# Attention and mixture of experts on one core: the copy of a head's output one tile later, and the projections of a slot in one chunk of 512 columns

**Profile.** One profiled execution on the slowest core, in us unless ns is written; L12 is line 12 of the kernel. 1 busy time (PEld: TensorE's weight loads), 2 busy tenths in 40 slices (PEclk: granted clock), 3 DMA queues, 4 the chain that ended last, 5 costly groups with the idle time before them and its releaser, 6 DMA issues. The chain is left out here.

```text
span 2749.5 us, 62330 instructions
## 1 busy us (share of the span) xinstructions
PE 2467.2 (90%) x19745; PEld 1528.5 (56%) x19747; DVE 1906.6 (69%) x2969; ACT 1644.6 (60%) x3394; POOL 637.8 (23%) x890
## 2 busy tenths in 40 slices
PE   7999999999999999999999997848879999999675
PEld 4344344344344444443443335638779999999665
DVE  5788888888888888888888864874334444444676
ACT  3677777777777777777777764523224444444333
POOL 1011212212112113103101003517720000001776
PEclk7799999999999999999999987979989999999888
DMA  4444544545445444444445425835622222222554
GB/s 97 80 89 76 106 76 86 95 73 91 93 75 90 92 73 94 90 77 91 75 73 93 82 48 178 264 111 200 208 97 72 72 69 72 71 70 88 152 164 139
DMA packets 209376, 278.03 MB, mean 101 GB/s; under 512 B 45752, under 2 KB 174104, under 8 KB 209184
## 3 DMA queue, kind: packets, MB, share of 16 engines
q1 hardware_dynamic: 196896, 241.94, 39.2%
q0 software_dynamic: 12288, 33.57, 3.8%
HBM read 91.79 MB, written 81.79 MB: 63 GB/s over the span
## 5 line engine op out<-in xcount | busy, mean ns | idle before, releaser
L421 DVE TENSOR_REDUCE rmax<-ps_rows 128x1 f32<-128x1024 f32 x1024 | 1253.5, 1225 | 263.8 <-PE ps_rows L489 248.4
L385 ACT ACTIVATE probs<-ps_cols 128x512 f32<-128x512 f32 x2048 | 1097.8, 598 | 170.1 <-PE ps_cols L503 100.6
L503 PE MATMUL ps_cols<-q_r,k_r 50*128 50x512 f32 x2048 | 802.0, 461 | 74.0 <-ACT probs L385 70.9
L489 PE MATMUL ps_rows<-k_r,q_r 48*128 48x512 f32 x2048 | 795.1, 459 | 4.1 <-DVE rmax L421 4.0
L514 PE MATMUL ps_o<-probs,v_st 128*32 128x256 f32 x8192 | 668.7, 399 | 0.0
L503 PEld LDWEIGHTS ps_cols<-q_r,k_r 50*128 50x128 f32 x2048 | 320.2, 188 | 491.7 <-ACT probs L385 356.4
L514 PEld LDWEIGHTS ps_o<-probs,v_st 128*32 128x32 f32 x8192 | 162.9, 109 | 367.1 <-ACT probs L385 224.0
L489 PEld LDWEIGHTS ps_rows<-k_r,q_r 48*128 48x128 f32 x2048 | 317.8, 188 | 20.4 <-DVE rmax L421 18.5
L299 POOL TENSOR_TENSOR mparts<-rmax,zeros 128x8 fp32r<-128x8 f32 x128 | 26.0, 203 | 1304.1 <-DVE rmax L421 1304.1
L1016 POOL DMA_INDIRECT ff_y_in<-rows_out,ff_to x128 | 127.3, 995 | 558.6 <-issue 558.3
L1295 DVE TENSOR_TENSOR ff_hT_lo<-ff_ps_h,ff_hT_hi 128x384 fp32r<-128x384 f32 x200 | 111.3, 557 | 175.1 <-ACT ff_hT_hi L1097 174.7
(11 more groups left out here) (189 smaller groups left out, 3452.7 us busy)
## 6 DMA issues: line engine op xcount, KB each, us to landing
q_r<-parts SPq DMA_DIRECT2D x768, 64.0 KB, 2.4
k_r<-parts SPq DMA_DIRECT2D x768, 64.0 KB, 2.5
rows_in<-zeros SPq DMA_DIRECT2D x136, 128.0 KB, 2.3
ff_u_in<-rows_in SPq DMA_DIRECT2D x136, 128.0 KB, 2.0
rows_out<-ff_sums SPq DMA_DIRECT2D x136, 128.0 KB, 1.9
ctx_d<-ctx_sb SPq DMA_DIRECT2D x8, 1024.0 KB, 4.7
ff_c_in<-ctx_d SPq DMA_DIRECT2D x64, 128.0 KB, 2.9
ff_x_in<-in_x SPq DMA_DIRECT2D x64, 128.0 KB, 2.8
```

Of the source, the lines that this page charges most:

```text
L385: nc.scalar.activation(probs[:, g % PROBS, j * MM_N:(j + 1) * MM_N], ps_cols[i % BANKS][:, :], ACT.Exp, scale=SCALE).then_inc(exp_done, 1)
L421: nc.vector.tensor_reduce(rmax[:, n % 2, qt:qt + 1], ps_rows[i % 2][:, :], AX.X, ALU.max).then_inc(rows_free, 1)
L489: mm = pe.matmul(ps_rows[i % 2][:, j * MM_N:(j + 1) * MM_N], q_r[HIGH_ROWS:HIGH_ROWS + KS, n % RING, qt * P:(qt + 1) * P], k_r[HIGH_ROWS:H ...
L503: pe.matmul(ps_cols[i % BANKS][:, :], k_r[0:KM, n % RING, kt * P:(kt + 1) * P], q_r[0:KM, n % RING, j * MM_N:(j + 1) * MM_N], start=True, ...
```

**Timings so far.**

- time, median of three runs: 2731.15 us (2725.33 to 2734.69)
- the profiled execution: time, span: 2751.58 us, 2749.5 us
- its granted TensorE clock, mean: 0.953
- PE busy: 2467.2 us, 90% of the span
- DVE busy: 1906.6 us, 69%
- ACT busy: 1644.6 us, 60%
- DVE row maximum (L421): x1024, 1225 ns each
- ACT exponential (L385): x2048, 598 ns each
- load of q_r, issue to landing: 2.4 us

**Task.**

```python
def _L0_attn_ref(x, qkv_w, qkv_b, out_w, out_b):
    B, S, _ = x.shape                                  # 8, 1024
    qkv = x @ qkv_w.T + qkv_b
    q, k, v = jnp.split(qkv, 3, axis=-1)
    q = q.reshape(B, S, NUM_HEADS, HEAD_DIM).transpose(0, 2, 1, 3)   # 16 heads of 16
    ...
    scores = jnp.einsum('bhqd,bhkd->bhqk', q, k) / np.sqrt(HEAD_DIM).astype(np.float32)
    attn = jax.nn.softmax(scores, axis=-1)
    context = jnp.einsum('bhqk,bhkd->bhqd', attn, v)
    context = context.transpose(0, 2, 1, 3).reshape(B, S, D_MODEL)
    return context @ out_w.T + out_b

x = _layernorm(x + _L0_attn_ref(x, ...), axis=-1)
x = _layernorm(x + _L0_ffn_ref(x, ...), axis=-1)
```

**Modification.** The copy of a head's output stands behind the exponentials of the next head's second tile instead of its first. A chunk has 512 columns instead of 256: for q and k 512 tokens of one tile of 128 outputs, for v two token tiles of 256 outputs. A slot (head) then has one chunk, in the misc turn after the third tile, and the second misc turn is gone; the same products are made in the same heads. The semaphore counts follow.

```diff
-    CH = 2 * P
+    CH = MM_N
...
-    N_CHUNKS = 24
-
-
-    def chunk_of(n, which):
+    N_CHUNKS = 12
+
+
+    def chunk_of(n):
         b, h = n // NH, n % NH
         if b + 1 >= B or h < 4:
             return None
-        c = 2 * (h - 4) + which
+        c = h - 4
+        if c < 4:
+            return ("qk", c // 2, c % 2, c)
         if c < 8:
-            return ("qk", c // 4, c % 4, c)
-        if c < 16:
-            return ("v", 0, c - 8, c)
-        return ("qk", 2 + (c - 16) // 4, c % 4, c)
...
+            return ("v", 0, c - 4, c)
+        return ("qk", 2 + (c - 8) // 2, c % 2, c)
...
             if kt == 2:
                 turns.append(("misc", n + 1 if n + 1 < HEADS else None, n - 1 if n else None,
-                              (n, 0) if chunk_of(n, 0) else None))
-            if kt == 5 and chunk_of(n, 1):
-                turns.append(("misc", None, None, (n, 1)))
+                              n if chunk_of(n) else None))
...
-                    nc.scalar.activation(v_sb[:, b % 2, c, :], bank, ACT.Copy).then_inc(pj_ev, 1)
+                    nc.scalar.activation(v_sb[:, b % 2, 2 * c:2 * c + 2, :],
+                                         bank.rearrange("p (t d) -> p t d", t=2), ACT.Copy).then_inc(pj_ev, 1)
...
-                    if kt == 0 and n:
+                    if kt == 1 and n:
                         evac_o(n - 1)
-                    if kt == 3 and chunk_of(n, 0):
-                        evac_chunk(n, 0)
-                    if kt == 6 and chunk_of(n, 1):
-                        evac_chunk(n, 1)
+                    if kt == 3 and chunk_of(n):
+                        evac_chunk(n)
...
                     if kind == "qk":
                         mm = qk_product(chunk_bank(i), TILES[o], slice(c * CH, (c + 1) * CH))
                     else:
-                        mm = v_product(chunk_bank(i), c)
+                        for t in range(2):
+                            mm = v_product(chunk_bank(i)[:, t * D:(t + 1) * D], 2 * c + t)
                     mm.then_inc(pj_done, 1)
...
-                if kt == 2 or kt == 5 and chunk_of(n, 1):
+                if kt == 2:
                     misc(next(order))
```

More of the change, by code:

```diff
@@ L59, in chunk_of, with chunk_no @@
             return None
-        c = 2 * (h - 4) + which
+        c = h - 4
+        if c < 4:
+            return ("qk", c // 2, c % 2, c)
         if c < 8:
-            return ("qk", c // 4, c % 4, c)
-        if c < 16:
-            return ("v", 0, c - 8, c)
-        return ("qk", 2 + (c - 16) // 4, c % 4, c)
-    def chunk_no(n, which):
-        return N_FIRST + N_CHUNKS * (n // NH) + chunk_of(n, which)[3]
+            return ("v", 0, c - 4, c)
+        return ("qk", 2 + (c - 8) // 2, c % 2, c)
+    def chunk_no(n):
+        return N_FIRST + N_CHUNKS * (n // NH) + chunk_of(n)[3]
     turns = [("rows", 0, qt) for qt in range(NT)]
@@ L274, in split_tile @@
                 n = 8 * (b - 1) + 2 * o
-                pool.wait_ge(pj_ev, N_FIRST + N_CHUNKS * (b - 1) + (4, 8, 20, 24)[o])
+                pool.wait_ge(pj_ev, N_FIRST + N_CHUNKS * (b - 1) + (2, 4, 10, 12)[o])
                 last = NH * (b - 1) + (7 if o < 2 else 15)
@@ L286, in stage_v @@
                 b, h = n // NH, n % NH
-                pool.wait_ge(pj_ev, 8 if b == 0 else N_FIRST + N_CHUNKS * (b - 1) + 16)
+                pool.wait_ge(pj_ev, 8 if b == 0 else N_FIRST + N_CHUNKS * (b - 1) + 8)
                 if n >= RING:
@@ L324, in _, with evac_chunk @@
         def _(act):
-            def evac_chunk(n, which):
-                kind, o, c, _ = chunk_of(n, which)
+            def evac_chunk(n):
+                kind, o, c, _ = chunk_of(n)
                 b = n // NH + 1
-                bank = chunk_bank(place[("misc", None, None, (n, 1))] if which else first_misc[n])
-                no = chunk_no(n, which)
-                act.wait_ge(pj_done, no + 1)
+                bank = chunk_bank(chunk_turn[n])
+                act.wait_ge(pj_done, chunk_no(n) + 1)
                 if kind == "qk":
@@ L347, in evac_o @@
                 nc.scalar.activation(o_sb[:, n % 2, :], ps_o[:, :], ACT.Copy).then_inc(o_ev, 1)
-            first_misc = {t[3][0]: i for i, t in enumerate(turns) if t[0] == "misc" and t[3] and not t[3][1]}
+            chunk_turn = {t[3]: i for i, t in enumerate(turns) if t[0] == "misc" and t[3] is not None}
             act.wait_ge(w_in, 16)
@@ L480, in free @@
                 if t[3] is not None:
-                    pe.wait_ge(pj_ev, chunk_no(*t[3]) + 1)
+                    pe.wait_ge(pj_ev, chunk_no(t[3]) + 1)
             def rows(n, qt, j):
@@ L532, in misc @@
                 if chunk is not None:
-                    kind, o, c, no = chunk_of(*chunk)
+                    kind, o, c, no = chunk_of(chunk)
                     if no == 0:
-                        pe.wait_ge(x_ready, 4 * (chunk[0] // NH + 1))
+                        pe.wait_ge(x_ready, 4 * (chunk // NH + 1))
                     if kind == "qk":
```

**Forecast.** Attention was taken to run at about 1.23 us per key tile, on VectorE's row maxima and about equally TensorE, with losses between runs. Gains of 76 and 17 us, less about 8 us, gave 2646 us, range 2622 to 2700 us.

**Outcome.** Change in run time: -2.5%.

| | before | after |
|---|---|---|
| time, median | 2732.92 us (2725.33 to 2736.1, 4 runs) | 2664.21 us (2659.65 to 2670.5, 4 runs) |
| the profiled execution's span | 2749.5 us | 2668.5 us |
| mean granted TensorE clock | 0.953 | 0.944 |

The ratio is 0.9754 (95% interval 0.9724 to 0.9784): 67 us less. The profiled execution of the kernel before was longer than its other runs (2751.58 us), so the two spans differ by more, 81 us.

What follows compares the result with a forecast made beforehand.

Steps and rivals of the forecast that it cites:

- The later copy gives back 0.6 us a head: At 127 head starts, ScalarE no longer idles for the last values product before copying: 0.6 us each, 76 us.
- the next values product wait 0.2 us for the copy: At the next head's first values product: it waits for the later output copy by perhaps 0.2 us.
- A chunk of 512 columns adds 0.65 us to the one turn that is left and saves the 0.92 us of the other: In 84 heads with chunks: first turn grows 0.65 us, second turn's 0.92 us goes; net 0.2 us each, 17 us.
- The other outcome that the forecast named: Long chunk holds its bank through its copy, values product waits for the late copy: about 2759 us; slower had chance 0.07.
- The load of the maxima costs 8 us: In heads without chunks, below 11 us: load issued behind twelve others may land too late; about 8 us taken off the gain.

**Why the prediction was right, and where its terms were off.**

The change takes 67 us off (ratio 0.9754), mainly because the later copy of a head's output removes a gap of 0.77 us at each head's start. Before, ScalarE stood there waiting for the last values product, so that it exponentiated late; TensorE's next score product waited 0.56 us for that, and with it the row scores for VectorE. That move alone, with the chunks left as they were, brought the kernel to 0.9776 of its time.

The forecast was 2646 us, and 2664 us came. Both gains came from where the forecast had them, but two terms of its sum were too small, on opposite sides. The gains were put at 93 us and were about 117 us by the lengths of the heads; the loss was put at 8 us and was about 50 us. Had the two misses not partly cancelled, the time would have lain farther off, so its nearness is in part luck.

- **The later copy gives back 0.6 us a head, 76 us in all.** The mechanism was right, the size too small: the whole 0.77 us went, 127 x 0.77 = 98 us, before losses. The forecast had the next values product wait 0.2 us for the copy. It hardly does, as the timeline of all engines in the changed kernel shows:

```profile
740.07 0.39 ACT L345 ACTIVATE o_sb<-ps_o 128x256 f32<-128x256 f32 x1
740.14 0.39 PE L499 MATMUL ps_cols<-q_r,k_r 50*128 50x512 f32 x1
...
740.51 0.16 PEld L510 LDWEIGHTS ps_o<-probs,v_st 128*32 128x32 f32 x8 [0.42 <-ACT o_sb L345]
```

  The copy ends at 740.46 us, while TensorE's score product still runs to 740.53 us. The gap of 0.42 us ahead of the values product's weights is hardly more than the 0.36 to 0.37 us of the tiles before it, where nothing is copied.

- **A chunk of 512 columns adds 0.65 us to the one turn that is left and saves the 0.92 us of the other: 0.2 us a head, 17 us.** Right, though the two numbers differ by 0.27 us. In a turn TensorE makes a chunk of the next batch entry's projections, and VectorE waits. The turn that is left grew from 0.57 to 1.25 us, by 0.68 us, and with the long chunk alone a head took 12.56 instead of 12.78 us and the kernel 0.9928 of its time, 20 us less. The removed turn paid little because the products in it only moved. The other outcome that the forecast named, a bank held through the chunk's copy for 0.6 us more, did not come.

- **The load of the maxima costs 8 us, in heads without chunks.** The first score product of a head needs these row maxima. The place was right, the size was the large miss: about 50 us. With the queue of SyncE, which issues this load, relieved in those heads and the same bytes moved, the changed kernel went from 0.9754 to 0.9567 of the time before, 51 us; the same relief was worth 0.4% (11 us) in the kernel before. So some 40 us of the loss, give or take 20 us by the intervals of the ratios, came only with the shorter heads.

  The forecast saw that the load is issued behind twelve others and may land too late in a head below 11 us, but it left out two things. One is how full the queue already is. Its work for a head takes 9.6 us (878.32 to 887.87 us, in a head where nothing stretches it), and the store of a batch entry's outputs falls into it just at the heads without chunks: at one such place the maxima's load came 11.8 us behind the one before, in heads of 10.75 us. The other is the clock. A wait of TensorE of 1.42 us was followed by its half clock, at which a tile takes 2.16 instead of 1.23 us. Six heads took 13.6 to 18.1 us in the seven batch entries after the first, 31 us over 10.75 each. The waits in them are only 5.7 us of that; about 25 us came in stretches at half clock.

The Trainium skill, "TensorE: Matmul & The Clock Gate", section "HAM oscillation — how this bites in real kernels", describes this chain: TensorE waits for a transfer, its clock drops to half, and the work behind the wait starts slow. The trace agrees in the order of events (granted clock 1.00 ahead of the wait, 0.55 behind it), but not in the length: that section draws waits of about 3 to 5 us, and here a wait of 1.42 us was followed by half clock. "Trainium Kernel Development and Optimization" of the Trainium skill, section "Key Constraints", says that issuing DMAs from several engines only saves the sequencer's issue time. Here that time is what ran out: 3.7 us for six loads at the least, 9.6 us in a head. Issuing from a second engine wasn't tried.

What stays open: whether the store of the outputs or the zeros would have sufficed to move, since both were moved together; why some groups of six loads take 4.2 to 5.2 us with no large store ahead of them; and which waits the clock follows. The last differs from one trace to the next (heads of over 15 us: five in the changed kernel behind its first batch entry, two with the copy alone). The first batch entry runs partly at half clock in every trace, for 24 us with the long chunk alone and 75 us after the change, against 65 us before; how much of the 50 us that is was not separated.

**What to carry to other kernels.**

When an engine in order waits for something that another has not finished yet, put that step one unit of work later, if nothing needs its result by then; here one moved line was worth 0.77 us at each of 127 heads' starts, before losses. Before counting such a gain in full, add up the issue time of every queue per unit of work and compare it with the new, shorter unit, at its worst place (here the store at a batch's end), not at the mean. And price a new wait of TensorE not only by its length but by the lower clock that may come behind it.

**What the runs showed of the hardware.**

A wait of TensorE of 1.4 us could cost much more than itself: in the changed kernel the head with such a wait and the one behind it took 16.11 and 18.11 us instead of 10.75, although TensorE then worked all through (19.00 us busy in a stretch of 19.00 at a granted clock of 0.55). Not every such wait was followed by the lower clock, and the length did not decide: in the changed kernel waits of 1.38 to 1.49 us were and waits of 1.33 and 1.34 us were not, but with the copy alone waits of 1.42, 1.43 and 1.54 us were not and one of 1.47 us was. With the queue relieved, no wait of over 0.9 us was left at the starts of the later batch entries, and no stretch at half clock there.

Six loads of 64 KB mostly took SyncE 3.7 to 3.8 us to issue. All seven groups right behind a store of 1 MB took 4.79 to 5.33 us, in the changed kernel's trace; the six groups right behind a load of 1 MB took 3.72 to 4.82 us. Stretched groups with neither ahead of them occurred too, up to 5.16 us.
